# The second norm's root: GpSimd power between scatters, or Newton steps on VectorE

### What is the reference?

```python
x = x + xattn(layernorm(x), ctx, ...)
h = (x - mean(x)) / sqrt(var(x) + 1e-5)          # the second norm
scores = softmax(h @ gate_w.T)
w, ids = top_k(scores, 6);  w = w / (sum(w) + 1e-20)
routed = sum over the six ids e of w_e * ((silu(h @ Wg_e) * (h @ Wu_e)) @ Wd_e)
shared = (silu(h @ Sg) * (h @ Su)) @ Sd
out = x + routed + shared
```

### What does the change do?

For blocks 0 and 1 nothing changes. From block 2 on DVE computes the root itself: it takes half of (var + eps) into VE2, makes a first guess from the bit pattern of var + eps by a shift and a subtraction, and refines it by three Newton steps, each a `square` and a `refine`. (The sign is left over from the guess and comes right after three refinements.) These instructions stand between those of block r. h of the block comes right after MS, ahead of SSG, and no longer waits for POOL. POOL's power, with its two waits, is left out for these blocks.

```diff
+NEWTON = 2
+SEED = float(0x5f3759df - 2 ** 31)
-                    if j == 2 and i < B:
+                    if j == 2 and i < NEWTON:
                         pool.wait_ge(s_v2, i + 1)
 ...
             def h_rows(b):
-                dve.wait_ge(s_r2, b + 1)
+                if b < NEWTON:
+                    dve.wait_ge(s_r2, b + 1)
-                v.tensor_scalar(HN[:, b, :], X[:, b, :], MV2[:, 0:1], RS2[:, 0:1],
+                v.tensor_scalar(HN[:, b, :], X[:, b, :], MV2[:, 0:1], (RS2 if b < NEWTON else NY)[:, 0:1],
+            def seed_shift():
+                return tick(v.tensor_scalar(NT[:], NH[:].bitcast(i32), 1, None, ALU.logical_shift_right))
+            def seed():
+                return tick(v.tensor_scalar(NY[:].bitcast(i32), NT[:], -1.0, SEED, ALU.mult, ALU.add))
+            def square():
+                return tick(v.scalar_tensor_tensor(NA[:], NY[:], VE2[:, 0:1], NY[:], ALU.mult, ALU.mult))
+            def refine():
+                return tick(v.scalar_tensor_tensor(NY[:], NA[:], -1.5, NY[:], ALU.add, ALU.mult))
 ...
+                newton = b is not None and b >= NEWTON
+                if newton:
+                    need(mv)
+                    nh = tick(v.tensor_scalar(NH[:], MV2[:, 1:2], LN_EPS, None, ALU.add))
+                    nv = tick(v.tensor_scalar(VE2[:], MV2[:, 1:2], LN_EPS, 0.5, ALU.add, ALU.mult))
+                elif b is not None:
 ...
+                    # in this order among the instructions of block r:
+                    #   need(nh) seed_shift | OH | need(sh) seed | RT | need(y) square | M
+                    #   need(a) refine | HW | need(y) square | MS
+                    #   need(a) need(refine()) need(square()) need(refine()) h_rows(b)
 ...
-                if b is not None and s is None:
+                if b is not None and b < NEWTON:
                     h_rows(b)
                 if s is not None:
                     ssg = ...
-                    if b is not None:
-                        h_rows(b)
```

More of the change, by code:

```diff
@@ L134, in program @@
         RS2 = sb("RS2", [128, 1])
+        NH = sb("NH", [128, 1])
+        NT = sb("NT", [128, 1], i32)
+        NA = sb("NA", [128, 1])
+        NY = sb("NY", [128, 1])
         ZG = sb("ZG", [128, 2, KD, 128])
@@ L842, in _ @@
                 if r is not None:
+                    if newton:
+                        need(nh)
+                        sh = seed_shift()
                     need(idf)
@@ L849, in _ @@
                                               chosen.unsqueeze(2).to_broadcast([128, TOPK, E]), ALU.is_equal))
+                    if newton:
+                        need(sh)
+                        y = seed()
                     need(td)
                     rt = tick(v.reciprocal(RT[:], TD[:]))
+                    if newton:
+                        need(y)
+                        a = square()
                     need(oh)
@@ L854, in _ @@
                     m = tick(v.tensor_reduce(M[:, r % 2, :], OH[:, r % 2, :, :].rearrange("p j e -> p e j"), AX.X, ALU.add))
+                    if newton:
+                        need(a)
+                        y = refine()
                     need(rt)
                     v.tensor_scalar(HW[:, r, :], TOP[:, 0:TOPK], RT[:, 0:1], None, ALU.mult)
+                    if newton:
+                        need(y)
+                        a = square()
                     need(m)
                     v.tensor_tensor(MS[:, r + 1, :], MS[:, r, :], M[:, r % 2, :], ALU.add).then_inc(s_m, 1)
+                    if newton:
+                        need(a)
+                        need(refine())
+                        need(square())
+                        need(refine())
+                        h_rows(b)
                 if i == 0:
                     group_bias(1)
-                if b is not None and s is None:
+                if b is not None and b < NEWTON:
                     h_rows(b)
```

### What did one profiled run look like?

The page is one execution under the profiler, slowest core; times in us unless marked ns, Lnnn a source line. Parts: engine busy times, 40 slices in busy tenths (PEclk is TensorE's granted clock), DMA queues, the critical chain, the costliest instruction groups (busy, mean ns, idle before and its releaser), DMA issues.

```text
span 293.5 us, 6558 instructions
## 1 busy us (share of the span) xinstructions
PE 258.8 (88%) x1674; PEld 225.0 (77%) x1674; DVE 145.1 (49%) x642; ACT 126.7 (43%) x374; POOL 183.0 (62%) x161
## 2 busy tenths in 40 slices
PE   6898766997979869999999999999999999999800
PEld 3495444776757569999999999999999999999700
DVE  3844886786776743544433333333333333334265
ACT  2524433333221354555555555555555555555300
POOL 9301257777887744677786776677766665487600
PEclk9999999797998999999999999999999999999965
DMA  6999999999943537999999999999999999989697
GB/s 162 391 430 427 419 365 388 385 397 390 339 144 141 171 114 182 329 331 349 345 353 342 325 325 321 332 328 326 322 321 331 333 331 333 335 159 168 102 319 234
DMA packets 50631, 89.08 MB, mean 304 GB/s; under 512 B 6577, under 2 KB 37378, under 8 KB 49570
## 3 DMA queue, kind: packets, MB, share of 16 engines
q1 hardware_dynamic: 29714, 63.75, 59.7%
q0 software_dynamic: 12816, 17.12, 27.9%
q10 hardware_dynamic: 8064, 7.80, 8.0%
HBM read 58.11 MB, written 30.54 MB: 302 GB/s over the span
## 4 chain that ended last, share of the span: by engine, by line
PE 58%; POOL 18%; DMA 10%; issue 7%; DVE 5%; ACT 1%; SPq 1%; POOLq 0%; DVEq 0%
PE PS L1144 29%; POOL x_slots L440 12%; PE PS L1156 10%; PE PS L1157 10%; PE PS L1013 5%; DMA acc<-PT,IDR 3%; POOL x_slots L443 3%; DMA x_slots<-HX,SLOT 2%; DMA X<-in_x 2%; DMA CT<-acc 2%; POOL RS L434 1%; PE PS L983 1%; PE PS L991 1%; DVE ST L695 1%; DVE X L935 1%
## 5 line engine op out<-in xcount | busy, mean ns | idle before, releaser
L1144 PEld LDWEIGHTS PS<-XT,WA 128*128 128x128 f32 (+1 forms) x852 | 105.4, 187 | 4.6 <-ACT XNT L550 1.0
L1144 PE MATMUL PS<-XT,WA 128*128 128x128 f32 (+1 forms) x852 | 106.0, 274 | 0.8 <-ACT XNT L550 0.8
L486 POOL DMA_INDIRECT acc<-PT,IDR x52 | 81.0, 1558 | 38.6 <-ACT PT L654 17.1
L890 DVE TENSOR_TENSOR AC<-SG,PS 128x128 f32<-128x128 f32 x71 | 20.5, 288 | 96.6 <-ACT SG L622 96.2
L654 ACT ACTIVATE PT<-PS,WT 128x256 f32<-128x256 f32 x70 | 33.2, 474 | 34.6 <-PE PS L1157 31.5
L440 POOL DMA_INDIRECT x_slots<-HX,SLOT x36 | 36.4, 1012 | 13.8 <-issue 10.0
L1156 PE MATMUL PS<-WA,AC 128*128 128x256 f32 x140 | 41.8, 380 | 0.0
L1157 PE MATMUL PS<-WB,AC 128*128 128x256 f32 x140 | 41.6, 379 | 0.0
L486 POOL DMA_INDIRECT out_rows<-PT,IDR x18 | 28.1, 1561 | 13.9 <-ACT PT L654 5.9
L543 ACT COPY XT<-PS 128x256 f32<-128x256 f32 x73 | 27.2, 372 | 20.8 <-PE PS L1013 19.0
L621 ACT ACTIVATE SG<-PS 128x128 f32<-128x128 f32 x71 | 19.7, 277 | 27.8 <-PE PS L1144 27.8
(11 more groups left out here) (147 smaller groups left out, 301.3 us busy)
## 6 DMA issues: line engine op xcount, KB each, us to landing
WA<-in_wa SPq DMA_DIRECT2D x71, 496.0 KB
x_slots<-WA SPq DMA_DIRECT2D x1, 8704.0 KB, 28.9
VXG<-x_slots ACTq DMA_DIRECT2D x56, 136.0 KB
WB<-in_wb SPq DMA_DIRECT2D x71, 48.0 KB
acc<-ZERO SPq DMA_DIRECT2D x2, 1152.0 KB, 18.9
VXG<-x_slots SPq DMA_DIRECT2D x8, 136.0 KB
CT<-in_ctxT SPq DMA_DIRECT2D x2, 512.0 KB, 6.1
X<-in_x SPq DMA_DIRECT2D x2, 512.0 KB, 6.4
```

What stands on the lines that cost most here:

```text
L486: pool.indirect_dma_start(acc[j], bass.IndirectOffsetOnAxis(ap=IDR[:, u:u + 1], axis=0), YS[:, u % YR, :], None, compute_op=ALU.add).then_ ...
L890: v.tensor_tensor(AC[:, w % 2, 0, :], SG[:, w % 2, 0, :], PS[:, 4 + w % 2, 0:128], ALU.mult)
L1144: last = mm(PS[0:n, (4 if c == 2 else 2) + w % 2, c % 2 * 128:(c % 2 + 1) * 128], WA[:, base:base + n], XT[:, w % 2, k, :], start=(k == 0) ...
```

### What were the times without the change?

| | |
|---|---|
| median of three timed runs | 294.59 us |
| the profiled execution's own time | 295.28 us |
| its span, first to last instruction | 293.5 us |
| busy: PE / PE weight loads / DVE / ACT / POOL | 258.8 / 225.0 / 145.1 / 126.7 / 183.0 us |
| chain that ended last | PE 58%, POOL 18%, DMA 10%, issue 7%, DVE 5% |
| scatters on POOL | from 39.42 to 105.27 us |
| expert stage on PE without a gap | from 110.22 to 265.88 us |
| tail | from 265.9 us |

### What happened to the run time?

Change in run time: -0.79%.

The changed kernel takes 293.06 us against 294.85 us for the kernel before (medians of 20 runs each on one chip); the ratio is 0.9921 [0.9902, 0.994]. By the ratio that is 0.79% or 2.3 us (the medians alone are 1.8 us apart): faster, as forecast, and 1.2 us less than the forecast's 3.5. The profiled run took 293.05 us, its span is 291.2 us.

The account below looks back on a forecast made before the run. POOL's scatters and powers were taken to set the dispatch stage's end. Powers gone (2.93 us) plus shorter scatters (at most 0.9) were taken as 3.5: profiled 295.28 to 291.8, median 294.59 to 291.1; range 289.5 to 293.4 us.

Parts of the forecast that it names:

- the second rival: Dispatch stage: DVE becomes the bound, POOL gains its reserve and stands; gain 1.6 us (0.6 to 2.8), 293.0; chance 0.18.
- the likeliest case: Dispatch stage: POOL still sets the end and its last scatter comes 3.5 us earlier, carried to the end; chance 0.48.
- first sign of being wrong: Dispatch stage: the forecast is wrong if POOL waits on SLOT L804 between blocks; no size given.
- POOL's powers and long scatters: POOL's row, blocks 2 to 7: six powers gone free 2.93 us, shorter scatters behind them 0.9 us at most.
- The Newton chain: DVE's dispatch step: ten one-column instructions replace one, so the step grows by 1.04 us.
- the upper end of 2.0: Rival, DVE's dispatch step: ten chained instructions cost 2.0 us; 0.3 to 5.2 us slower, say 1.5, 296.1; chance 0.06.
- the reserve of 1.58: Block 7: SLOT is written 1.58 us before POOL's first scatter, the tightest place; claimed enough to keep POOL from waiting.
- DVE becomes the bound: Same as the second rival: PE's clock falls every other step, DVE's step 8.5 us at worst; chance 0.18.
- The seam: Dispatch to expert stage: list and scatter both move by about 3.5 us, as does PE's closed run.
- the list lets go of the scatter: Rival at the seam: list comes later, scatter lands in 2.4 us, PE's 1.73 us wait goes; 4.7 gained, 289.9; chance 0.20.
- The shared port: Rival, dispatch stage: new two-input DVE instructions shut POOL out for up to 5.4 us; loses 1.5 us, 296.1; chance 0.03.

Follow-up runs that it names:

- experiment four: Changed kernel, list store where it was, plus needless PE products in dispatch steps 2 to 8; ratio 0.9883 [0.9858, 0.9907] to the kernel before.
- experiment one: Changed kernel with six idle powers, whose results nobody reads, put back on POOL at their old places; ratio 0.9973 [0.9948, 0.9997] to the kernel before.

### Why was the prediction right, and which of its steps failed?

The direction was right, and the time lies in the range because the range took in the second rival, which is nearer to what happened than the likeliest case. The prediction's own first sign of being wrong, POOL waiting on SLOT between blocks, came true.

**POOL's powers and long scatters: right.** From first to last scatter POOL took 64.89 us before and takes 62.86 now. Long scatters went from 1.76 to 0.46 us, 1.30 where at most 0.9 was allowed, and 2.25 us of waits came. That leaves 62.86 - 64.89 - 2.25 + 1.30 = -2.98 for the powers; the forecast had 2.93. In the kernel of experiment four, where POOL waits for nothing after its first scatter, the row is 61.04 us, 3.85 shorter: the upper end of the forecast's 2.9 to 3.85.

**The Newton chain: mis-sized by a fifth.** A warm step is 7.85 us, 1.27 above 6.58, where 1.04 was forecast. From MS to h it is 0.78 (0.70 forecast), and each pair between independent instructions took 0.19 to 0.20, not 0.14. That is far from the upper end of 2.0 and below the 1.7 from which that rival decides: it is out.

**"It is why I believe that the reserve of 1.58 suffices": this step failed.** It rested on PE's clock, which was to hold once h no longer came late. In steps 7 and 8 it did. In steps 3 and 4 it did not, since there PE waits for MS and not only for h (2.97 and 1.43 us), and the longer DVE step makes that wait longer. In the kernel before PE stood 2.38 and 0.86 us at these places; its clock held in step 3 (1.13 us for the four products) and fell in step 4, behind a wait of 2.04 us for h. The timeline of PE before:

```profile
42.92 0.43 PE L1077 MATMUL PS<-M,CST 128*128 128x64 f32 x2 [2.38 <-DVE MS L858]
...
44.24 1.13 PE L1096 MATMUL PS<-WGS,ZT 128*128 128x256 f32 x4
...
49.22 0.43 PE L1077 MATMUL PS<-M,CST 128*128 128x64 f32 x2 [0.86 <-DVE MS L858]
...
51.92 0.44 PE L1088 MATMUL PS<-CST,HX 128*128 128x128 f32 x2 [2.04 <-DVE HX L743]
...
52.85 1.91 PE L1096 MATMUL PS<-WGS,ZT 128*128 128x256 f32 x4
```

In the changed kernel each of the two steps with the clock down cost DVE 1.1 to 1.2 us more than a warm one. With steps of 8.92, 9.07 and then 7.85 us, h of block 7 came at 84.77, where it had been at 84.68: up to there DVE as a whole gained nothing. Before, on the timeline of DVE:

```profile
84.68 0.41 DVE L743 TENSOR_SCALAR HX<-X,MV,RS 128x256 f32<-128x256 f32 x1 [1.42 <-POOL RS L434]
```

Behind h the clock held, and SLOT of block 7 was written at 93.01 instead of 93.90: 0.89 us earlier, where the prediction had seen up to 1.75. These 0.89 and 1.30 of the reserve of 1.58 are the 2.19 us by which block 7's first scatter moved (93.29 for 95.48); then POOL waited. The rival "DVE becomes the bound" is what happened, with two slow steps in place of every other one. It had a gain of 1.6 us (0.6 to 2.8); 2.3 were measured. Experiment four shows the condition under which the likeliest case would have held, and the forecast's 3.5 us agree with that kernel's ratio: 0.0117 of 295.29 is 3.45 us, with half the interval's 0.7 on either side.

**The seam: half right.** Nearly all of POOL's gain was carried: 2.17 us at the last scatter, 1.96 at the closed run and at PE's last expert product. The span's 2.3 us have 0.3 more from the tail, which no term of the sum explains. But the picture did not move as a whole. The list follows the last h, which gained nothing, and is stored only 0.72 us earlier, 2.61 us behind the fifth tile's scatter where it had been 1.16. So the condition of the rival "the list lets go of the scatter" was met, and the scatter landed after 3.19 us instead of 6.29. The rival's gain did not come: now the load behind that scatter, issued 0.60 us after the list, took 5.40 us instead of 2.08, and PE kept 1.36 of its 1.73 us. The rival had put this second meeting at about 0.5.

**The shared port: did not take it back.** In sum the scatters lost 1.30 us of length, though 36 instructions with two SBUF inputs were added. The Trainium skill (SBUF — State Buffer, "SBUF: two separate sides") gives the pair to the side that starts first, for the whole of such an instruction, if the GpSimd side reads SBUF. The traces agree where it can be seen. From 0.15 us for each new instruction the prediction estimated up to 5.4 us, and the traces show why it cost so little. Over all kernels of this study, a scatter that starts 0.07 us into OH takes 1.32 us, one that starts 0.18 us into it 1.20, at 0.30 us 1.10, and from 0.46 us on the usual 0.96: it loses what is left of OH but for some 0.12 us. One such meeting in the kernel of experiment four, on the timelines of DVE and POOL:

```profile
64.13 0.55 DVE L876 TENSOR_TENSOR OH<-IOE,HX 128x384 f32<-128x384 f32 x1
```

```profile
64.31 1.20 POOL L446 DMA_INDIRECT x_slots<-HX,SLOT  x1 [0.30 <-issue]
```

The squares and refinements are 0.14 to 0.28 us long, so there is little to lose: the four scatters that start inside one in the changed kernel take 0.96 to 0.97 us.

### What carries over to other kernels?

When an engine is freed by moving work to another that is level with it, work out the other's slowest step and not only its usual one: here the wait for a third engine in two steps used up the whole reserve. A cost that was hidden behind the first engine's wait, as the late logits were, comes to light when that wait goes. Where the granted clock of a row of steps differs, a few needless products can show whether the clock is the cause; here two filled steps were not enough, since the fall moved to step 8, and in the kernel that held the clock steps 2 to 8 were filled. Making the freed side faster still can lose: with one Newton step PE only idled longer and started the next stage at the lower clock.

### What was not expected of the hardware?

A scatter that directly follows a power of POOL takes 1.04 to 1.05 us instead of 0.96, also where no DVE instruction waits for the power (six of six in experiment one). Needless products of 128 columns did not show as a loss: with 30 of them in steps 2 to 8 the kernel was no slower than the changed one (0.9883 and 0.9921), and 24 ahead of the expert stage were worth 2.3 us there (0.9958 against 0.9881). And a store of 1 KB in 128 pieces took 3.9 us to land in the changed kernel; the load of the fifth tile's rows, issued at 102.82 beside it, took 5.40 us where the eight loads of SP take 2.2 in the median. That the store is the cause is argued, not shown.
